# Level-1 and level-2 image patches transposed from the layout of the gathers, without a regrouping in device memory

## The chip, the cores and the metric

The kernel runs on one core of one Trainium2 chip. The metric is device time in microseconds (us) of one execution. The engines are PE (TensorE, matrix products), DVE (VectorE), ACT (ScalarE), POOL (GpSimd) and SP (SyncE, which here only issues transfers); each has its own instruction stream, and they meet through counting semaphores. Sixteen DMA engines carry the transfers that SP, ACT and POOL issue. SBUF is the on-chip memory of 128 partitions, PSUM (`BK` in the code, 8 banks) is where PE writes.

## The reference

The program is one vision tower: a three-level patch embedding, an attention block, and a top-2 mixture of 16 experts, for 16 images of 256 tokens with 192 features. The change lies in the patch embedding alone:

```python
def _level(x, idx, W, b, p, gp):                 # p = 1, 2, 4 for levels 0, 1, 2; gp = 16
    Bsz, C, H, _ = x.shape                       # 16 images, 3 channels, 64 x 64
    h = H // p
    t = x.reshape(Bsz, C, h, p, h, p).transpose(0, 2, 4, 3, 5, 1).reshape(Bsz, h * h, p * p * C)
    t = t[:, idx]                                # patches in the order of a Hilbert curve
    t = t.reshape(Bsz, h * h // gp, gp * p * p * C)   # 16 patches make a token
    return t @ W.T + b                           # 256, 64, 16 tokens a image, 64 features each
outs = [outs[0]] + [_interp_linear(o, n_tokens) for o in outs[1:]]   # 64 and 16 tokens to 256
y = jnp.concatenate(outs, axis=-1)
h = y @ Wf.T + bf                                # 192 features
h = h + attention(layernorm(h)); h = h + experts(layernorm(h))
```

## The kernel before

The program is written engine by engine; there is no scheduler. Each engine's block is a fixed list of instructions with hand-placed waits. It has a start-up (about the first 64 us), a pipeline over the 16 images (`over_images`: embedding, attention, router), and the experts (`moe_*`), whose weights are streamed. The change touches the start-up only.

**Gathers (POOL, L1886 to L1913).** The host gives each level as rows, one per patch position, with all images side by side: `x2` has 256 rows of 16 x 48 numbers, `x1` 1024 rows of 16 x 12, `x0` 4096 rows of 16 x 3. POOL issues 42 indirect transfers of 128 rows each: 2 for level 2 (into `g2`), 8 for level 1 (`g1r`), then 32 for level 0 (`g0`; the prediction counts them as gathers 0 to 31). Between the level-0 gathers stand waits on other engines' progress, at gathers 9, 12, 17, 20, 24 and 29. After them POOL writes padding rows to the experts' slot table (L1915, L1918) and then serves the images. `g2` and `g1r` lie in the tile `pixels`, and `hrow`, which the results of all three levels fill, lies over them. ACT's first instruction of the image pipeline (L1396, tile `xs0`) waits for all 32 level-0 gathers.

**Regrouping (SP, L852 to L865).** A gather leaves each patch in a partition of its own. A token is 16 patches side by side, so SP stores `g2` to `g2_d` in device memory and loads it back as `x2r`, [token of an image x 768]; the same for `g1r` through `g1_d` into `g1`, [token x 16 patches x all images]. Each is a store, a wait for it, and a load:

```python
sp.dma_start(g1_d.rearrange("(p c) n -> p c n", p=P), g1r[:, :, :]).then_inc(s["st_g1"], 16)
sp.wait_ge(s["st_g1"], 16)
sp.dma_start(g1[:, :, :], g1_d.rearrange("(t g) n -> t g n", g=GP)).then_inc(s["ld_g1"], 16)
```

**Folded weights (PE `fold`, ACT `copies`).** Per level `W.T` is multiplied by its third of `Wf.T` once, so that a token goes to 192 features in one product: `w2f` (768 rows, as 6 chunks of 128), `w1f` (192 rows, 2 of 96), `w0f` (48 rows). PE transposes the raw weights, ACT copies them to `wT`, PE multiplies, ACT copies `w2f` and `w1f` back, DVE copies `w0f`, and the experts' first bias `b1r` is transposed on the way (`b1T`). One semaphore, `pe_wf`, tells that all of it stands in PSUM.

**Level 2, then level 1 (PE `level2`, `level1`).** PE transposes `x2r` (12 squares), ACT copies them to `x2Ts`, PE multiplies with `w2f`, DVE adds the bias (`o2s`), SP stores `o2s` to `o2_d` and reloads it token by token into `hrow` (L867, L871; `level_rows` in the trace). For level 1 DVE first reorders `g1` to `g1t` (L1579), PE transposes it (16 times), ACT copies to `x1Ts`, PE multiplies with `w1f`, ACT copies the products into `hrow` (L1329). In between ACT issues two transfers that write the experts' biases, 16 x 128 copies, to `bias_d` (L1320, L1321; `expert_biases` in the trace).

Of the kernel before, what the change touches and what calls it, by code (L numbers as in the profile page):

```python
# [15 lines left out]
def vit_tower(nc, x0, x1, x2, w0t, w1t, w2t, b012, wft, bf, idx0, idx1, idx2, w_qkv, w_out, b_out, ln_g, ln_b,  # L16
# [30 lines left out]
    NX1, NX2 = X1 // KH, X2 // P  # L47
    G1, B2 = GP // NX1, P // T2
    assert X0 + T2 + T1 == P
# [23 lines left out]
    g1_d = nc.dram_tensor("level1_patches", (idx1.shape[0], x1.shape[1]), fp32).ap()  # L73
    g2_d = nc.dram_tensor("level2_patches", (B, idx2.shape[0], C2), fp32).ap()
# [12 lines left out]
    with ctx:  # L87
# [22 lines left out]
        w2s = sb("w2s", [P, NX2, EM])  # L110
# [54 lines left out]
        g1 = carve(pixels, n_pixels)([T1, GP, B * C1])  # L165
# [14 lines left out]
        x2r = early([P, B // B2, X2])  # L180
        x2Ts = early([P, B // B2, NX2, P])
# [27 lines left out]
        g1t = under_qs([P, B // 2, X1])  # L209
        under_qs([P, B // 2, X1])  # L210
        padt2 = under_qs([P, PR, RW])
        x1Ts = under_qs([KH, B // 2, NX1, P])
        w2f = sb("w2f", [P, NX2, E])
# [101 lines left out]
        def hidden(t):  # L315

            if t < NEARLY:
# [8 lines left out]
                 "pe_wT act_wT pe_wf act_wf dve_wf dve_g1 dve_b pe_x2T_ act_x2T_ pe_o2 dve_o2 st_o2 ld_x2 ld_o2 pe_x1T_ act_x1T_ pe_o1 act_o1 st_g2 st_g1 ld_g1 st_qA0 st_qA1 st_qB0 st_qB1 ld_qk0 ld_qk1 ld_mx0 ld_mx1 pool_var1 pool_var2 pool_var3 pool_ln pool_h2 pool_r "  # L326
# [449 lines left out]
        def _(sp):  # L776
            sp.dma_start(i2[:, :], idx2.rearrange("(p c) -> p c", p=P)).then_inc(s["ld_idx2"], 16)
            sp.dma_start(i1[:, :], idx1.rearrange("(p c) -> p c", p=P)).then_inc(s["ld_idx1"], 16)
# [73 lines left out]
            by_image = g2_d.rearrange("b (p c) n -> c p b n", p=P)  # L852
            rows = g2_d.rearrange("(k b) (t g) n -> k (b t) (g n)", b=B2, g=GP)
# [26 lines left out]
        def _(pe):  # L880
# [6 lines left out]
            def fold():  # L887
                flat = BK[:, 0:2, :].rearrange("p b n -> p (b n)")
                for c in range(NX2):
                    transpose(flat[0:EM, c * P:(c + 1) * P], w2s[:, c, :], P)  # L890
# [16 lines left out]
                for c in range(FC):  # L907
                    last = transpose(BK[:, 7, c * NE:(c + 1) * NE], b1r[:, c * P:(c + 1) * P], NE)
# [1220 lines left out]
```

## Time and profile before

| | |
|---|---|
| time, 3 runs | 771.8, 772.93, 776.13 us; median 772.93 |
| the profiled execution | 775.13 us; its span, first to last instruction, 773.4 |
| PE, DVE, ACT, POOL busy | 90%, 59%, 48%, 50% of the span |
| mean granted clock of PE | 0.973 |
| the 32 level-0 gathers | first starts at 15.7 us, last at 62.0 |

The times include about 1.7 us that lie outside the span. Places below are us from the span's start. A gather's row shows the time that POOL took to issue it, not when its rows had landed.

### The profile page before, as it was taken

The page shows a single profiled execution, that of the slowest core. Times are in us where ns is not written, and L with a number is a line of the kernel's source. Part 1 is how long each engine was busy: PE and PEld are TensorE (multiplying, and loading weights), DVE is VectorE, ACT ScalarE, POOL GpSimd, SP SyncE. Part 2 cuts the span into 40 slices and gives each one's busy share as a digit, 9 for nine tenths or more (in the row PEclk, how much of TensorE's full clock was granted, in tenths as well). Part 3 has the DMA queues.
Part 4 walks back from the last instruction along what each step waited for, and adds up shares of the span by engine and source line. Part 5 has one row for each costly group of instructions (what it writes and reads, how often), then busy time and mean ns, then how long its engine had stood idle before and what let it go on. Part 6 is the DMA issues. An engine that isn't in the chain of part 4 may idle for free.

```text
span 773.4 us, 22570 instructions
## 1 busy us (share of the span) xinstructions
PE 699.7 (90%) x7799; PEld 604.3 (78%) x7799; DVE 455.0 (59%) x1321; ACT 367.9 (48%) x882; POOL 389.2 (50%) x599
## 2 busy tenths in 40 slices
PE   3466799999999999999889889999999999999995
PEld 2355577777776777777567888999999999999995
DVE  7400356788888888888876555444444444443448
ACT  1121256676666666666565333343343353343353
POOL 7573222557777777777666534334334334334322
PEclk9987999999999999999899999999999999999998
DMA  8776444544444444444419542847527542569559
GB/s 185 170 120 183 113 90 108 122 99 105 113 104 108 105 112 115 109 109 110 110 50 262 159 120 79 218 147 201 165 57 202 161 122 82 152 181 281 155 208 338
DMA packets 96842, 110.76 MB, mean 143 GB/s; under 512 B 18465, under 2 KB 85106, under 8 KB 96434
## 3 DMA queue, kind: packets, MB, share of 16 engines
q1 hardware_dynamic: 79250, 79.64, 40.0%
q0 software_dynamic: 11792, 27.18, 11.6%
q10 hardware_dynamic: 5712, 2.79, 2.2%
q8 instruction: 52, 0.85, 0.5%
q14 instruction: 36, 0.29, 0.1%
HBM read 142.22 MB, written 33.96 MB: 228 GB/s over the span
## 4 chain that ended last, share of the span: by engine, by line
issue 40%; PE 17%; POOL 17%; DVE 13%; DMA 4%; POOLq 4%; SPq 3%; ACT 2%; DVEq 0%; another core or an unknown queue 0%; ACTq 0%
POOL pixels L766 5%; PE BK L884 4%; POOL slot_rows L1978 3%; PE BK L1019 3%; POOLq L765 3%; DVE negmax L1635 2%; PE BK L978 2%; POOL pair_rows L756 2%; POOL rs L1927 2%; PE BK L998 2%; POOL hr L1967 2%; DVE hr L750 1%; DVE hr L745 1%; PE BK L1030 1%; PE BK L950 1%
## 5 line engine op out<-in xcount | busy, mean ns | idle before, releaser
L544 ACT ACTIVATE pixels<-BK,shared 128x128 f32<-128x128 f32 x474 | 131.2, 375 | 196.4 <-PE BK L501 153.0
L501 PE MATMUL BK<-pixels,shared 64*128 64x128 f32 x2844 | 175.2, 274 | 4.8 <-DVE pixels L710 2.4
L756 POOL DMA_INDIRECT pair_rows<-pixels x79 | 78.6, 995 | 198.7 <-DVE pixels L719 174.6
L501 PEld LDWEIGHTS BK<-pixels,shared 64*128 64x128 f32 x2844 | 169.5, 188 | 8.5 <-issue 5.1
L520 PE MATMUL BK<-shared,pixels 64*128 64x192 f32 x1752 | 161.7, 331 | 1.9 <-DVE pixels L719 1.0
L520 PEld LDWEIGHTS BK<-shared,pixels 64*128 64x128 f32 x1752 | 144.2, 190 | 3.2 <-issue 3.1
L1635 DVE TENSOR_REDUCE negmax<-BK 128x6 f32<-128x1536 f32 x64 | 112.4, 1757 | 27.2 <-PE BK L998 24.7
L1376 ACT ACTIVATE shared<-BK 128x1536 f32<-128x1536 f32 x64 | 92.8, 1450 | 9.8 <-PE BK L1019 8.8
L1978 POOL DMA_INDIRECT slot_rows<-xr,adr x64 | 64.9, 1013 | 36.7 <-issue 13.6
L705 DVE TENSOR_TENSOR pixels<-pixels 128x1 int32<-128x1 f32 x60 | 9.6, 160 | 106.9 <-PE BK L487 106.9
L998 PE MATMUL BK<-shared 96*128 96x256 bf16 x384 | 55.2, 282 | 3.0 <-DMA shared<-qk_parts 1.7
L1019 PE MATMUL BK<-shared 99*128 99x256 bf16 x384 | 53.9, 278 | 0.8 <-ACT shared L1376 0.7
L1933 POOL TENSOR_TENSOR shared<-shared 128x512 bf16<-128x512 f32 (+1 forms) x32 | 29.2, 911 | 47.2 <-ACT shared L1357 46.5
L1030 PE MATMUL BK<-shared,v 128*32 128x256 f32 x768 | 51.2, 385 | 1.0 <-ACT oT L1382 1.0
L718 DVE TENSOR_TENSOR pixels<-BK,shared 128x192 f32<-128x192 f32 x73 | 26.1, 357 | 40.5 <-PE BK L520 40.2
L998 PEld LDWEIGHTS BK<-shared 96*128 96x128 bf16 x384 | 35.8, 100 | 14.6 <-DVE negmax L1635 5.0
L1019 PEld LDWEIGHTS BK<-shared 99*128 99x128 bf16 x384 | 35.7, 99 | 12.1 <-ACT shared L1376 4.3
L1911 POOL DMA_INDIRECT pixels<-x,i x32 | 31.9, 996 | 15.7 <-issue 9.5
L766 POOL DMA_DIRECT2D pixels<-slot_rows x64 | 37.1, 580 | 4.2 <-issue 4.1
L1382 ACT ACTIVATE oT<-BK 128x256 f32<-128x256 f32 x48 | 18.2, 382 | 39.5 <-PE BK L1030 39.5
L1927 POOL TENSOR_TENSOR rs<-var,mhalf 128x2 f32<-128x2 f32 x48 | 34.1, 710 | 3.8
L1595 DVE BATCH_NORM_STATS2 st<-hr 128x6 f32 (+1 forms) x64 | 19.5, 348 | 27.9 <-ACT hr L1402 27.9
(245 smaller groups left out, 1099.1 us busy)
## 6 DMA issues: line engine op xcount, KB each, us to landing
shared<-ew SPq DMA_DIRECT2D x150, 288.0 KB
shared<-ew SPq DMA_DIRECT2D x75, 576.0 KB
shared<-qk_parts SPq DMA_DIRECT2D x112, 96.0 KB
shared<-expert_biases SPq DMA_DIRECT2D x75, 99.0 KB
pixels<-slot_rows POOLq DMA_DIRECT2D x64, 104.0 KB
qk_parts<-shared SPq DMA_DIRECT2D x32, 192.0 KB, 2.0
shared<-qk_parts SPq DMA_DIRECT2D x16, 288.0 KB
shared<-pair_rows SPq DMA_DIRECT2D x12, 384.0 KB, 8.0
```

Source lines behind the costliest of these rows:

```text
L501: last = nc.tensor.matmul(hidden(t)[h * HC + c], w1h[w][rows, (k + h) % NK, c * P:(c + 1) * P], xtT[p][rows, k, :], start=(c == 0 and k == ...
L520: last = nc.tensor.matmul(Y[h], hT[p][rows, c * P:(c + 1) * P], w2b[w][rows, c, :], start=(c == 0), stop=(c == FC - 1))
L544: last = nc.scalar.activation(hT[p][:, c * P:(c + 1) * P], hidden(t)[c], ACT.Gelu, bias=bias[w][:, c:c + 1])
L756: nc.gpsimd.indirect_dma_start(pair_d, bass.IndirectOffsetOnAxis(t_dst[:, t:t + 1], 0), ysum[t % NB][:, :], None).then_inc(s[f"m_sc{t % NB ...
L766: nc.gpsimd.dma_start(xt[t % NB][:, :], slot_d[ds(at, P), :]).then_inc(s[f"m_f{t % NB}"], 16)
L998: last = nc.tensor.matmul(S[:, a, t * T:(t + 1) * T], qs[p][0:KS, h, t * P:(t + 1) * P], ks[p][0:KS, h, :], start=True, stop=True)
L1019: last = nc.tensor.matmul(dst[:, a, t * T:(t + 1) * T], ks[p][:, h, t * P:(t + 1) * P], qs[p][:, h, :], start=True, stop=True)
L1030: last = nc.tensor.matmul(dst[32 * a:32 * a + 32, 0:T], v[p][:, t, GU * g + a, :], pT[:, GU * g + a, t * T:(t + 1) * T], start=(t == 0), s ...
L1376: nc.scalar.activation(pT[:, HU * u:HU * u + HU, :], src[:, :, :], ACT.Exp).then_inc(s["act_exp"], 1)
L1635: nc.vector.tensor_reduce(negmax[:, :, HU * u:HU * u + HU].rearrange("p t h -> p h t"), S[:, :, :].rearrange("p a (t k) -> p a t k", t=TT) ...
L1927: nc.gpsimd.tensor_tensor(rs[:, :], var[:, :], mhalf[:, :], ALU.pow).then_inc(done, 1)
L1978: nc.gpsimd.indirect_dma_start(slot_d, bass.IndirectOffsetOnAxis(adr[p][:, k, t:t + 1], 0), xr[p][:, t, k, :], None).then_inc(s[f"st_id{p} ...
```

## The change

The two device-memory buffers and the six transfers through them are gone. Instead each patch's numbers are turned where they lie:

* Level 2: ACT reorders `g2` to `g2t`, [patch pair's partition x image x 96], 96 numbers being two neighbouring patches. PE transposes `g2t` image by image (16 of them, in two halves `images2`), ACT copies each half to `x2Ts`, [96 x (image, token) x 8]. A token's 768 numbers are now 8 chunks of 96, so `w2f` has 8 chunks of 96 rows. The left operand of a product steps through `x2Ts` by 8 numbers.
* Level 1: `idx1` is loaded by two transfers, so that 8 patches of a half token land in one partition. One DVE copy makes `g1t`, [half token x image x 96]; PE transposes it (16 times) straight into pairs of images; ACT copies in two halves.
* `pe_wf` fires twice: after the folded weights of levels 2 and 1, and after the rest. `b1T` is copied by DVE, and ACT issues the bias transfers behind its copies of level 1.
* `g2t`, `x1Ts` and `g1t` get other places in the tile `shared`; POOL's waits stand at gathers 9, 12, 16, 20, 25 and 28.

```diff
-    NX1, NX2 = X1 // KH, X2 // P
+    NX1, NX2 = X1 // KH, X2 // KH
...
         def _(sp):
             sp.dma_start(i2[:, :], idx2.rearrange("(p c) -> p c", p=P)).then_inc(s["ld_idx2"], 16)
-            sp.dma_start(i1[:, :], idx1.rearrange("(p c) -> p c", p=P)).then_inc(s["ld_idx1"], 16)
+            for c in range(NX1):
+                sp.dma_start(i1[c * T1:(c + 1) * T1, :], idx1.rearrange("(t h g) -> h t g", h=NX1, g=G1)[c]) \
+                    .then_inc(s["ld_idx1"], 16)
...
-            sp.wait_ge(s["ga2"], 16 * (T2 * GP // P))
-            for c in range(T2 * GP // P):
-                sp.dma_start(by_image[c], g2[:, c, :].rearrange("p (b n) -> p b n", n=C2)).then_inc(s["st_g2"], 16)
             for dst, src in behind_rows:
                 sp.dma_start(dst, src).then_inc(s["ld_const"], 16)
-            sp.wait_ge(s["st_g2"], 16 * (T2 * GP // P))
-            for k in range(B // B2):
-                sp.dma_start(x2r[:, k, :], rows[k]).then_inc(s["ld_x2"], 16)
-            sp.wait_ge(s["ga1"], 16 * (T1 * GP // P))
-            sp.dma_start(g1_d.rearrange("(p c) n -> p c n", p=P), g1r[:, :, :]).then_inc(s["st_g1"], 16)
-            sp.wait_ge(s["st_g1"], 16)
-            sp.dma_start(g1[:, :, :], g1_d.rearrange("(t g) n -> t g n", g=GP)).then_inc(s["ld_g1"], 16)
             sp.wait_ge(s["dve_o2"], 1)
...
+            def images2(h):
+                if h:
+                    pe.wait_ge(s["act_wf"], 1)
+                else:
+                    pe.wait_ge(s["act_g2"], 1)
+                for b in range(h * B2, (h + 1) * B2):
+                    last = transpose(BK[0:KH, b // 4, b % 4 * P:(b % 4 + 1) * P], g2t[:, b, :], P)
+                last.then_inc(s["pe_x2T_"], 1)
...
             def level2():
...
+                images2(1)
+                pe.wait_ge(s["dve_g1"], 1)
+                for h in range(2):
+                    if h:
+                        pe.wait_ge(s["act_wf"], 2)
+                        pe.wait_ge(s["dve_wf"], 1)
+                    for b in range(h * B2, (h + 1) * B2):
+                        pair = BK[0:KH, 4 + b // 4, :].rearrange("p (k c a t) -> p k c a t", k=2, c=NX1, a=2)
+                        last = transpose(pair[:, b % 4 // 2, :, b % 2, :], g1t[:, b, :], P)
+                    last.then_inc(s["pe_x1T_"], 1)
                 for k in range(B // B2):
+                    pe.wait_ge(s["act_x2T_"], k + 1)
                     for c in range(NX2):
-                        last = nc.tensor.matmul(BK[:, 7, k * E:(k + 1) * E], x2Ts[:, k, c, :], w2f[:, c, :],
+                        last = nc.tensor.matmul(BK[:, 0, k * E:(k + 1) * E], x2Ts[:, k * P:(k + 1) * P, c], w2f[:, c, :],
                                                 start=(c == 0), stop=(c == NX2 - 1))
...
             def copies():
+                act.wait_ge(s["ga2"], 16 * (T2 * GP // P))
+                nc.scalar.activation(g2t[:, :, :].rearrange("p b (c n) -> p c b n", n=C2),
+                                     g2[:, :, :].rearrange("p c (b n) -> p c b n", n=C2), ACT.Copy).then_inc(s["act_g2"], 1)
...
+            dve.wait_ge(s["ga1"], 16 * G1)
+            nc.vector.tensor_copy(g1t[:, :, :].rearrange("p b (g c) -> p g b c", c=C1),
+                                  g1r[:, :, :].rearrange("p g (b c) -> p g b c", c=C1)).then_inc(s["dve_g1"], 1)
             lanes()
```

On POOL the 32 level-0 gathers keep their number; rows stand with the instruction's line, its operands and what it waits for. Before, from gather 8 on (`pixels<-x,i 128x48` is a level-0 gather, `x8` that eight follow):

```order
L1911 DMA pixels<-x,i 128x48 x8
L1911 DMA pixels<-x,i 128x48 [waits dve_wf,act_wf]
L1911 DMA pixels<-x,i 128x48 x2
L1911 DMA pixels<-x,i 128x48 [waits act_x2T_]
L1911 DMA pixels<-x,i 128x48 x4
L1911 DMA pixels<-x,i 128x48 [waits dve_g1]
L1911 DMA pixels<-x,i 128x48 x2
L1911 DMA pixels<-x,i 128x48 [waits act_x1T_]
L1911 DMA pixels<-x,i 128x48 x3
L1911 DMA pixels<-x,i 128x48 [waits dve_o2]
L1911 DMA pixels<-x,i 128x48 x4
L1911 DMA pixels<-x,i 128x48 [waits ld_o2]
```

The same place on POOL after the change:

```order
L1908 DMA pixels<-x,i 128x48 x8
L1908 DMA pixels<-x,i 128x48 [waits act_x2T_]
L1908 DMA pixels<-x,i 128x48 x2
L1908 DMA pixels<-x,i 128x48 [waits dve_wf]
L1908 DMA pixels<-x,i 128x48 x3
L1908 DMA pixels<-x,i 128x48 [waits act_x1T_]
L1908 DMA pixels<-x,i 128x48 x3
L1908 DMA pixels<-x,i 128x48 [waits dve_o2]
L1908 DMA pixels<-x,i 128x48 x4
L1908 DMA pixels<-x,i 128x48 [waits act_o1]
L1908 DMA pixels<-x,i 128x48 x2
L1908 DMA pixels<-x,i 128x48 [waits ld_o2]
```

Gather 9 waits for ACT's first half of level 2 instead of for the folded weights, the wait for `dve_g1` is gone, one for level 1's products (`act_o1`) has come, and the wait for the reloaded level-2 rows stands before gather 28 instead of 29.

On ACT, the start-up's list before (`wT`, `w2f`, `w1f`, `b1T` are weights, `shared` holds `x2Ts` and `x1Ts`):

```order
L1307 ACTIVATE wT<-BK 64x1008 [waits pe_wT]
L1310 ACTIVATE w2f<-BK 128x1152 [waits pe_wf]
L1312 ACTIVATE w1f<-BK 96x384
L1314 ACTIVATE b1T<-BK 128x96
L1317 ACTIVATE shared<-BK 128x1536 [waits pe_x2T_]
L1320 DMA expert_biases<-b1T 128x16x6 [waits act_wf]
L1321 DMA expert_biases<-eb 2048x1x192
L1324 ACTIVATE shared<-BK 96x2048 [waits pe_x1T_]
```

And after:

```order
L1299 ACTIVATE shared<-pixels 128x2x16x48 [waits ga2]
L1302 ACTIVATE wT<-BK 64x1008 [waits pe_wT]
L1305 ACTIVATE w2f<-BK 96x1536 [waits pe_wf]
L1308 ACTIVATE w1f<-BK 96x384
L1312 ACTIVATE shared<-BK 96x1024 [waits pe_x2T_] x2
L1317 ACTIVATE shared<-BK 96x1024 [waits pe_x1T_] x2
L1321 DMA expert_biases<-b1T 128x16x6 [waits dve_wf]
L1322 DMA expert_biases<-eb 2048x1x192
```

The reordering copy of level 2 stands first, and the two bias transfers have moved from between the copies of level 2 and level 1 to behind both.

## Rows read from the trace of the kernel before

**Rows 1.** Timeline of POOL: start, duration (us), line, operands, [idle before it <- what ended that].

```profile
15.68 0.94 POOL L1911 DMA_INDIRECT pixels<-x,i  x1 [0.30 <-issue]
...
25.68 1.16 POOL L1911 DMA_INDIRECT pixels<-x,i  x1 [0.30 <-issue]
33.07 0.95 POOL L1911 DMA_INDIRECT pixels<-x,i  x1 [6.23 <-DVE w0f L1575]
...
35.58 1.56 POOL L1911 DMA_INDIRECT pixels<-x,i  x1 [0.30 <-issue]
37.44 1.73 POOL L1911 DMA_INDIRECT pixels<-x,i  x1 [0.30 <-issue]
...
61.98 0.95 POOL L1911 DMA_INDIRECT pixels<-x,i  x1 [0.30 <-issue]
```

**Rows 2.** Timeline of ACT; ACTq is ACT issuing a transfer.

```profile
30.35 1.13 ACT L1310 ACTIVATE w2f<-BK 128x1152 f32<-128x1152 f32 x1 [15.24 <-remote]
31.38 0.48 ACT L1312 ACTIVATE w1f<-BK 96x384 f32<-96x384 f32 x1
34.83 1.45 ACT L1317 ACTIVATE shared<-BK 128x1536 f32<-128x1536 f32 x1 [2.84 <-PE BK L884]
34.84 0.47 ACTq L1320 DMA_DIRECT2D expert_biases<-b1T  x1
39.12 1.87 ACT L1324 ACTIVATE shared<-BK 96x2048 f32<-96x2048 f32 x1 [2.84 <-PE BK L884]
...
64.45 0.28 ACT L1396 ACTIVATE xs<-pixels 128x96 f32<-128x96 f32 x1 [8.39 <-DMA pixels<-x,i]
```

**Rows 3.** Timeline of PE; one transpose is one record, one other product two.

```profile
12.05 1.49 PE L884 MATMUL BK<-ident,w2s 128*64 128x128 f32 x6 [12.05 <-issue]
...
15.17 4.21 PE L897 MATMUL BK<-wf,wT 64*128 64x192 f32 x12 [1.09 <-issue]
19.17 1.48 PE L901 MATMUL BK<-wf,wT 64*96 64x192 f32 x4
20.58 0.88 PE L903 MATMUL BK<-wf,wT 64*48 64x192 f32 x4
...
23.60 0.82 PE L884 MATMUL BK<-ident,b1r 16*128 16x16 f32 x6
32.00 2.80 PE L884 MATMUL BK<-ident,shared 128*128 128x128 f32 x12 [7.57 <-ACT b1T L1314]
37.16 1.93 PE L884 MATMUL BK<-ident,shared 128*96 128x128 f32 x16 [2.37 <-DVE shared L1579]
38.92 4.07 PE L930 MATMUL BK<-w2f,shared 128*128 128x192 f32 x24
```

**Rows 4.** Timeline of SP; SPq is SP issuing a transfer.

```profile
1.33 0.42 SPq L778 DMA_DIRECT2D i<-idx  x1
...
28.57 0.46 SPq L865 DMA_DIRECT2D pixels<-level_patches  x1
43.61 0.37 SPq L867 DMA_DIRECT2D level_rows<-shared  x1
52.23 0.79 SPq L871 DMA_DIRECT2D pixels<-level_rows  x2
```

**Rows 5.** Timeline of DVE.

```profile
35.05 1.96 DVE L1579 COPY shared<-pixels 64x1536 f32<-64x1536 f32 x2 [2.77 <-DMA pixels<-level_patches]
37.12 1.93 DVE L1585 COPY pixels<-w0f 48x1536 f32<-48x1536 f32 x2
43.03 0.56 DVE L1588 TENSOR_TENSOR shared<-BK,hbias 128x384 f32<-128x384 f32 x1 [3.98 <-PE BK L930]
```

**Rows 6.** DMA queues (packets, MB, share of 16 engines), 43.6 to 48 us; q10 ACT's, q0 POOL's.

```profile
q10 hardware_dynamic: 849, 0.65, 114.7%
q0 software_dynamic: 26, 0.02, 3.6%
```

**Rows 7.** DMA queues, 54 to 54.5 us; q1 is SP's.

```profile
q1 hardware_dynamic: 116, 0.08, 51.5%
```

More of the change, by code:

```diff
@@ L109, in vit_tower @@
         w1s = sb("w1s", [KH, NX1, EM])
[L110 removed]
+        w2s = sb("w2s", [P, X2 // P, EM])
         wf = sb("wf", [EM, 3, E])
@@ L179, in vit_tower @@
         qs, ks = [early([KM, HEADS, T], bf16)], [early([KM, HEADS, T], bf16)]
-        x2r = early([P, B // B2, X2])
-        x2Ts = early([P, B // B2, NX2, P])
+        x2Ts = early([KH, B * T2, NX2])
+        early([P, 2 * B // B2 * X2 - B * T2 * NX2])
         o2s = early([P, B // B2, E])
@@ L900, in fold @@
                     at = X2 + c * KH
-                    nc.tensor.matmul(BK[0:KH, 5, c * E:(c + 1) * E], wT[:, at:at + KH], wf[:, 1, :], start=True, stop=True)
+                    last = nc.tensor.matmul(BK[0:KH, 6, c * E:(c + 1) * E], wT[:, at:at + KH], wf[:, 1, :], start=True, stop=True)
+                last.then_inc(s["pe_wf"], 1)
+                images2(0)
                 for p in range(2):
-                    nc.tensor.matmul(BK[LV0[p], 6, 0:E], wT[:, X2 + X1:X2 + X1 + X0], wf[:, 0, :], start=True, stop=True)
+                    nc.tensor.matmul(BK[LV0[p], 7, 0:E], wT[:, X2 + X1:X2 + X1 + X0], wf[:, 0, :], start=True, stop=True)
@@ L904, in fold @@
                 pe.wait_ge(s["dve_b"], 1)
                 for l in range(3):
-                    last = nc.tensor.matmul(BK[:, 6, E:2 * E], brep[:, l, :], wf[:, l, :], start=(l == 0), stop=(l == 2))
+                    last = nc.tensor.matmul(BK[:, 7, E:2 * E], brep[:, l, :], wf[:, l, :], start=(l == 0), stop=(l == 2))
                 for c in range(FC):
-                    last = transpose(BK[:, 7, c * NE:(c + 1) * NE], b1r[:, c * P:(c + 1) * P], NE)
+                    last = transpose(BK[:, 7, 2 * E + c * NE:2 * E + (c + 1) * NE], b1r[:, c * P:(c + 1) * P], NE)
@@ L914, in level2 @@
                 for k in range(B // B2):
+                    pe.wait_ge(s["act_x2T_"], k + 1)
                     for c in range(NX2):
-                        at = k * NX2 + c
-                        last = transpose(BK[:, at // 4, at % 4 * P:(at % 4 + 1) * P], x2r[:, k, c * P:(c + 1) * P], P)
-                last.then_inc(s["pe_x2T_"], 1)
-                pe.wait_ge(s["dve_wf"], 1)
-                pe.wait_ge(s["dve_g1"], 1)
-                for b in range(B // 2):
-                    for c in range(NX1):
-                        at = b * NX1 + c
-                        last = transpose(BK[0:KH, 3 + at // 4, at % 4 * P:(at % 4 + 1) * P],
-                                         g1t[:, b, c * KH:(c + 1) * KH], P)
@@ L926, in level2 @@
-                last.then_inc(s["pe_x1T_"], 1)
-                pe.wait_ge(s["act_x2T_"], 1)
-                for k in range(B // B2):
-                    for c in range(NX2):
-                        last = nc.tensor.matmul(BK[:, 7, k * E:(k + 1) * E], x2Ts[:, k, c, :], w2f[:, c, :],
+                        last = nc.tensor.matmul(BK[:, 0, k * E:(k + 1) * E], x2Ts[:, k * P:(k + 1) * P, c], w2f[:, c, :],
                                                 start=(c == 0), stop=(c == NX2 - 1))
```

85 lines of the change are left out of this document (38 added, 47 removed).

## Prediction

> **What bounds the kernel now.** The change touches only the first 64 us, so I read there what the image pipeline waits for, and then what had held that back. ACT's first instruction of the pipeline (`xs`, L1396) starts at 64.45 after 8.39 us of idling, and what ended the wait is a gather [rows 2]. The last of the 32 level-0 gathers is issued at 61.98 [rows 1]. So the end of the start-up is the end of POOL's train of gathers, and everything else counts only where POOL waits for it.
>
> The train has a pace: 0.94 of work and 0.30 of idling, a start every 1.25 us [rows 1]. From the first at 15.68, gather 31 would start at 15.68 + 31 x 1.25 = 54.4. It starts 7.5 us later. The rows say where: gather 8, at 25.68, takes 1.16 instead of 0.95 (0.2); gather 9 comes after 6.23 of idling instead of 0.30 (5.9); and two gathers take 1.56 and 1.73 (1.4 more), both while DVE runs its reordering and filling copies from 35.05 to 39.05 [rows 1, 5]. Together 7.5.
>
> Next, what gather 9 waited for: `act_wf` and `dve_wf`, the folded weights. PE's last product behind `pe_wf` ends at 23.60 + 0.82 = 24.42 [rows 3], yet ACT starts the copy only at 30.35, and the profile names no engine for that ("remote") [rows 2]. 5.9 us lie between PE's end and ACT's start; I call it the late release. The rows show that it happened, not why. None of the regrouping transfers is what gather 9 waits for. They set the later steps: the load of `g1` is issued at 28.57, DVE reorders at 35.05, PE transposes level 1 from 37.16, and the level-2 store leaves at 43.61 [rows 3 to 5].
>
> **The change, part by part.** Durations are from the profiled execution, and places are in its span.
>
> *SP.* One index transfer more costs about 0.47 (0.42 and a gap) on everything SP issues behind it [rows 4]; PE's start on the raw weights moves from 12.05 to 12.5. The six regrouping transfers go, and with them the path over 28.57 and 35.05.
>
> *PE up to the first `pe_wf`.* The level-2 fold has 16 records instead of 12; 12 took from 15.17 to 19.17, 0.333 each [rows 3]. It runs 15.64 to 20.97. Level 1's four take the 1.41 from 19.17 to 20.58, so the first `pe_wf` comes at 22.4. The first eight new transposes cost 0.233 each as at 32.00 (2.80 / 12), to 24.3; the remaining weights take the 3.84 from 20.58 to 24.42, so the second `pe_wf` comes at 28.1. The 0.12 of the row at 37.16 (1.93 / 16) is the other bound of a transpose.
>
> *ACT.* Its new reordering copy of `g2` moves 1536 columns, like L1317 (1.45), and must end before the copy of `wT` may start, about 14.6: ACT idles there now, so it costs nothing as long as level 2's gathers have landed by 13. Then `w2f`, 1536 columns, 1.45: 22.4 to 23.9; `w1f` 0.48; the first half of `x2Ts`, 0.94 (half of L1324's 1.87) [rows 2], to 25.3. Gather 9 now waits for this one and would be reached at 25.68 + 1.16 + 0.30 = 27.1: 1.8 to spare. The stall of 5.9 goes, if the first `pe_wf` is not late by more than 1.8.
>
> *The rest of PE and ACT.* From 28.1 PE has 24 transposes without a transfer to wait for: at 0.233 they end at 33.7, at 0.12 at 31.0. ACT's last copy of 0.94 ends 34.6 or 32.0, and the bias transfers leave right behind it; before they left at 34.84 [rows 2]. I take 34.7, since the row nearest in time, at 32.00, is the slow one. DVE's one copy of `g1` (0.98, half of L1579) stands ahead, so the lengthening of 1.4 falls to about 1.1. Level 2's 32 records at 0.17 (4.07 / 24) [rows 3] end at 39.1, and with DVE's 0.56 [rows 5] the store leaves at 39.8 instead of 43.61. The waits of gathers 12, 16, 20 and 25 are met 1 to 2 us before POOL is there (gather 16 at 35.9 needs 34.6; gather 20 at 41 needs 39.8; gather 25 at 47 needs level 1's products, 39.1 + 5.4, and ACT's copies, about 45.6).
>
> *The wait that is next.* Gather 28 needs the level-2 rows back in `hrow`; unhindered it starts at about 52.0. Before, the store left at 43.61 and the reload at 52.23, 8.6 us later [rows 4]: while ACT's bias copies ran (q10 at 114.7% of the engines from 43.6 to 48) q1 has no row at all [rows 6], and the reload was still moving in 54 to 54.5 [rows 7]. If the bias copies leave at the same time as before, 34.7, and the store again gets nothing until they are done, the reload again lands at 54.5, however early the store left. Gather 28 then starts about 0.5 later, at 55.0 (an estimate for the landing and POOL's waking), and gather 31 at 55.0 + 3 x 1.25 = 58.75. Against 61.98 that is 3.2 us less. After gather 31 nothing changes: the padding rows and the images follow as before.
>
> The sum: 775.13 - 3.2 = 771.9 for the profiled execution's own time (773.4 of span and 1.7 around it). That execution lies 2.2 above the median of the runs, 772.93; on the median the sum is 769.7, which is my number. The bounds of the term: bias copies leaving at 32.0 instead of 34.7 give 2.7 more, at 36.5 (a first `pe_wf` late by 2) 1.8 less: 767.0 to 771.5. About 0.5% (3.9 us) is what a measurement of this kernel can tell from no change.
>
> **The rivals.**
>
> *The store slips in between the bias copies.* It now leaves 3.8 us earlier. POOL's queue got 3.6% from 43.6 to 48 [rows 6], so another queue is served now and then. If the store is served in one of these gaps, the reload is home before 52 and nothing holds the train: gather 31 starts at 61.98 - 5.9 - 0.3 = 55.8, 6.2 us earlier: 766.7. The Trainium skill (DMA: Bandwidth & Descriptors, section Queues, rings and completion order) says that a DMA engine goes round its queues packet by packet, a packet being at most 64 descriptors; by it the store would be served in the gap and 766.7 would stand. The 4.4 us without a row of q1 agree with it only if such a packet of q10 lasts that long. Against this rival stands the left operand of level 2, which now steps through `x2Ts` by 8 numbers. No row shows a strided weight load; taken at twice the 0.17 per record, the 32 end at 44.6, the store leaves at 45.3, later than before, and the held case stands. The Trainium skill (SBUF — State Buffer, section Door 1: The DMA port swizzle) says that reads which cross to a new line of 16 bytes at each element pay a penalty, and 8 numbers are 32 bytes; by it the forecast stands. No row here bears it out.
>
> *Nothing to give back.* The late release has no engine behind it in the profile. If the timed runs mostly lack it, their trains already end near 56 and the held reload makes the new one end at 58.75: 772.6 if the store slips in, 775.6 if not. For it: the runs reach down to 771.8, 3.3 below the profiled execution. Against it: one of three lies above that execution, at 776.13.
>
> *Slower.* The late release comes again, but behind the second `pe_wf` and the level-1 transposes, which now stand ahead of the bias copies. Each 5.9 there moves the bias copies, the reload and gather 28: one, 28.1 to 34.0, brings them to about 38.3 and the train's end to 62.4, no gain; from two on (44.2) it ends at 68.2, 6.2 later, 779. It decides from 38.0 on. The DMA engines are lighter loaded in that stretch without the regrouping, which speaks against it.
>
> **How the numbers follow.** The forecast (held once, 767.0 to 771.5) has 0.44, the store slipping in (about 766.7) 0.22, nothing to give back (772.6 to 775.6) 0.27, slower 0.07. The range from 766.3 to 774.8 leaves out the slower case, the far end of the third and a little below. Faster by over 0.5% means below 769.1: the second case, and four tenths of the first, 0.40; slower the last case, 0.07; the rest, 0.53, is no change that can be told.
>
> **What would show it.** POOL's gather 9 at about 27.1 with 0.30 of idling: the stall is gone; a gap there with ACT's first half of `x2Ts` as its end: the late release lives on. The next gap at gather 28, ended by the reload, with SP's reload about 52: held; no gap and a reload before 49: slipped in. The bias copies leaving at 34.7, the level-2 products taking 0.17 a record, and one long gather beside DVE's copy of `g1` test the terms. The prediction is wrong if the pipeline's first `xs` starts where it did (64.4), or if it moves to 61.2 and the time does not follow.

## The result and the profile after

The change made the kernel slower: 777.53 us (median of 42 runs) against 772.14 (42 runs of the kernel before on the same chips), a ratio of 1.0068, 95% interval 1.0052 to 1.0084. The forecast was 769.7, with a chance of 0.07 for slower by over 0.5%: it is wrong in value and in sign. The profiled execution took 777.34 us with a span of 775.6, at a granted clock of 0.976 of full speed; before it was 0.973, so the clock is not the cause. Every ratio here compares the faster runs of two kernels, which in the sitting of the first four experiments leaves out 7 of 23 runs of the kernel before; over all runs there the kernel before with one wait added has medians of 774.77 against 773.85, a ratio of 1.0012 where the table below gives 1.0059.

The same views as ahead of the prediction, now of the kernel after. POOL's train of level-0 gathers, its long rows and its holds (start, duration, then the idle time before it and what ended it):

```profile
23.20 1.83 POOL L1908 DMA_INDIRECT pixels<-x,i  x1 [0.30 <-issue]
...
26.58 0.95 POOL L1908 DMA_INDIRECT pixels<-x,i  x1 [0.31 <-issue]
33.06 1.59 POOL L1908 DMA_INDIRECT pixels<-x,i  x1 [5.54 <-ACT shared L1312]
...
52.47 0.94 POOL L1908 DMA_INDIRECT pixels<-x,i  x1 [0.30 <-issue]
58.77 0.95 POOL L1908 DMA_INDIRECT pixels<-x,i  x1 [5.35 <-ACT pixels L1327]
...
66.27 0.95 POOL L1908 DMA_INDIRECT pixels<-x,i  x1 [0.31 <-issue]
```

The last gather starts at 66.27 where it was 61.98 [rows 1]. From 15.69, 31 steps of 1.25 give 54.4. Gather 6, beside DVE's copy of `g1`, takes 0.88 too long; gather 9 is held 5.24 too long and takes 0.64 too long; gather 25 is held 5.05 too long: 66.2. So the stall of gather 9 is still there, and a hold that the kernel before did not have has come at gather 25.

ACT in the same stretch:

```profile
30.06 1.45 ACT L1305 ACTIVATE w2f<-BK 96x1536 f32<-96x1536 f32 x1 [13.97 <-remote]
...
46.53 0.98 ACT L1327 ACTIVATE pixels<-BK 64x384 f32<-64x384 f32 x2 [9.33 <-PE BK L931]
54.34 0.98 ACT L1327 ACTIVATE pixels<-BK 64x384 f32<-64x384 f32 x2 [6.83 <-issue]
56.51 1.99 ACT L1327 ACTIVATE pixels<-BK 64x384 f32<-64x384 f32 x4 [1.19 <-remote]
68.82 0.28 ACT L1394 ACTIVATE xs<-pixels 128x96 f32<-128x96 f32 x1 [10.32 <-DMA pixels<-x,i]
```

PE's products that these copies wait for:

```profile
21.37 1.48 PE L897 MATMUL BK<-wf,wT 64*96 64x192 f32 x4
...
35.97 7.89 PE L923 MATMUL BK<-w2f,shared 96*128 96x192 f32 x32
43.70 5.36 PE L931 MATMUL BK<-w1f,shared 96*128 96x192 f32 x32
```

PE ends the last product behind the first `pe_wf` at 22.85, and ACT starts `w2f` at 30.06: the late release is 7.2 us long, where it was 5.9 [rows 2, 3]. PE ends the level-1 products at 49.06, and ACT gets the last ones at 56.51: 7.5 us late. Gather 25 waits for just these copies. The regrouping transfers are gone, and the DMA engines are little used while `w2f` is late. The stretch from 18 to 30 us in the kernel before and in the kernel after (length, busy time and count for PE, its weight loads, DVE, ACT and POOL, then granted clock, DMA share and GB/s):

```profile
18.00:30.00 12.00, 6.42 (x25) 4.70 (x23) 4.93 (x23) 0.00 (x0) 6.83 (x7) 1.00 0.83 236
```

```profile
18.00:30.00 12.00, 10.45 (x39) 7.84 (x38) 7.33 (x27) 0.00 (x0) 7.50 (x7) 1.00 0.15 25
```

The DMA share falls from 0.83 to 0.15, and the release is no earlier for it.

The image pipeline's first `xs` moves from 64.45 [rows 2] to 68.82, by 4.4 us; the span grew by 2.2, the median by 5.4. One span alone varies by some us further on; a table below sets the start of the images against the times of all runs.

DVE shows that more than PE's news is late. These small steps each wait for a semaphore that DVE itself raised:

```profile
25.69 0.15 DVE L1560 TENSOR_SCALAR lane_i<-pid 128x1 int32<-128x1 f32 x1 [0.79 <-remote]
27.11 0.15 DVE L1561 TENSOR_SCALAR lane_i<-lane_i 128x1 int32<-128x1 int32 x1 [1.27 <-DVE lane_i L1560]
27.82 0.15 DVE L1562 CAST lane<-lane_i 128x1 f32<-128x1 int32 x1 [0.55 <-DVE lane_i L1561]
29.22 0.16 DVE L1563 SCALAR_TENSOR_TENSOR lane<-lane,pid 128x1 f32<-128x1 f32 x1 [1.24 <-DVE lane L1562]
29.92 0.16 DVE L1564 SCALAR_TENSOR_TENSOR lane<-lane 128x1 f32<-128x1 f32 x1 [0.54 <-DVE lane L1563]
30.11 0.15 DVE L1565 TENSOR_SCALAR lane<-pid 128x1 f32<-128x1 f32 x1
```

While POOL issues gathers, and until 2.4 us after its stop at 27.53, the steps lie 0.70 or 1.40 us apart; from 29.92 on they follow each other within 0.2. ACT was told of `w2f` at that moment, 30.06.

The lateness is not there from the start. POOL issues gathers at the same pace from 2.92 on, and yet in the kernel after ACT's copy of `wT` starts 0.04 us behind PE's last transpose (14.76 + 0.28), and DVE's casts 0.03 behind its own fills, whose semaphore they wait for (20.90 + 1.63). POOL goes on at 33.06, and at 43.90 DVE still starts its bias add 0.04 behind PE's last level-2 product (35.97 + 7.89):

```profile
14.76 0.28 PE L871 MATMUL BK<-ident,w0s 48*64 48x48 f32 x1
```

```profile
15.08 1.00 ACT L1302 ACTIVATE wT<-BK 64x1008 f32<-64x1008 f32 x1 [3.19 <-PE BK L871]
```

```profile
20.90 1.63 DVE L1527 MEMSET xr<- 128x832 f32 x2
22.56 0.38 DVE L1531 CAST tri<-tri 128x128 bf16<-128x128 f32 x1
...
43.90 0.56 DVE L1586 TENSOR_TENSOR shared<-BK,hbias 128x384 f32<-128x384 f32 x1 [10.06 <-PE BK L923]
```

The news that is late falls due at 22.85 and from 45 on. So the train runs for a while, 10 to 20 us in these rows, before news comes late; what builds up in that time no run here shows.

SP's store of the level-2 rows and their reload:

```profile
44.48 0.38 SPq L855 DMA_DIRECT2D level_rows<-shared  x1
53.76 0.80 SPq L858 DMA_DIRECT2D pixels<-level_rows  x2
```

The store left 0.9 later than before, not 3.8 earlier, and the reload 1.5 later [rows 4]. Gather 28 starts at 62.52, long after the reload, and is not held.

### The profile page after: what moved, and what is told of

It is laid out like the page before. It is cut to its first block, busy times and chain, and to the rows that moved or that the text cites. A ratio compares the mean times of both kernels' runs of the same rounds, so it can differ in the third digit from the quotient of the medians.

```text
span 775.6 us, 22595 instructions
## 1 busy us (share of the span) xinstructions
PE 704.7 (91%) x7815; PEld 608.7 (78%) x7815; DVE 454.2 (59%) x1321; ACT 369.9 (48%) x884; POOL 389.3 (50%) x599
## 4 chain that ended last, share of the span: by engine, by line
issue 37%; PE 20%; POOL 17%; DVE 12%; POOLq 4%; DMA 3%; ACT 3%; another core or an unknown queue 2%; SPq 1%; DVEq 0%; ACTq 0%
POOL pixels L764 5%; PE BK L871 4%; POOL slot_rows L1975 3%; PE BK L1011 3%; POOLq L763 3%; DVE negmax L1633 2%; POOL pair_rows L754 2%; PE BK L970 2%; POOL rs L1924 2%; PE BK L990 2%; POOL hr L1964 2%; PE BK L1022 2%; PE BK L499 1%; DVE hr L748 1%
## 5 line engine op out<-in xcount | busy, mean ns | idle before, releaser
L1633 DVE TENSOR_REDUCE negmax<-BK 128x6 f32<-128x1536 f32 x64 | 112.4, 1757 | 27.9 <-PE BK L990 25.5
L1011 PE MATMUL BK<-shared 99*128 99x256 bf16 x384 | 54.5, 280 | 0.8 <-ACT shared L1374 0.7
L716 DVE TENSOR_TENSOR pixels<-BK,shared 128x192 f32<-128x192 f32 x73 | 26.1, 357 | 46.0 <-PE BK L518 43.9
L1930 POOL TENSOR_TENSOR shared<-shared 128x512 bf16<-128x512 f32 (+1 forms) x32 | 29.2, 911 | 46.2 <-ACT shared L1355 45.4
```

Of the source, the lines that this page charges most:

```text
L1011: last = nc.tensor.matmul(dst[:, a, t * T:(t + 1) * T], ks[p][:, h, t * P:(t + 1) * P], qs[p][:, h, :], start=True, stop=True)
L1633: nc.vector.tensor_reduce(negmax[:, :, HU * u:HU * u + HU].rearrange("p t h -> p h t"), S[:, :, :].rearrange("p a (t k) -> p a t k", t=TT) ...
```

## The experiments

**Theory after the result.** While POOL issues its train, news between engines (a semaphore that one raises and another waits for) comes late, and it passes when POOL stops. Then a wait in the train that depends on such news costs a stop of 5 to 6 us wherever it stands, and the change added one. **Rivals:** the level-1 arithmetic itself is late; ACT's bias copies on the DMA engines hold things up; the release has a time of its own near 30 us; the traffic of the gathers, not their issue, is what disturbs.

### The waits alone

In the kernel after, the new wait taken out:

```diff
-                    if at == 25:
-                        pool.wait_ge(s["act_o1"], 4)
```

> The changed kernel without POOL's wait for act_o1 before gather 25; all else as changed. Theory (the new wait sits behind ACT's level-1 products, which are told late, and holds the gather train 5.05 us longer than its pace): gathers 25 to 27 go on at 1.25 us, gather 28 then waits for the reloaded level-2 rows, which landed at 57.0 in the changed kernel; last gather at about 61, against 66.3 and 62.0, so 5 us less than the changed kernel, about the time of the kernel before (ratio to before 0.998 to 1.002). Rival (the loss is in the images or in the 96-row level 2, not in the train): within 1 us of the changed kernel, ratio 1.006 or more.

The same two lines added to the kernel before (its gather 25 has no wait):

> The kernel before with one wait added: POOL waits for act_o1 before gather 25. Theory: ACT's last level-1 copy ended at 56.06 in the kernel before and gather 25 started at 54.48, so the train ends about 2 us later (64 instead of 62): ratio 1.002 to 1.004. Rival: no change, ratio 1.000.

All six waits between the level-0 gathers taken out, of the kernel after and of the kernel before:

> The changed kernel with none of the six waits between POOL's level-0 gathers. Theory (waits in the train are the whole loss): the last gather is issued at about 56 and the images start when the level-2 rows are reloaded and PE has passed them, about 60 to 61 instead of 68.8: 6 to 8 us less than the changed kernel, ratio to before 0.994 to 0.998. Rival (the gathers themselves delay what the other engines tell each other, so that without the pauses level 2 and level 1 end later): the train ends at 56, but PE waits for the level-2 rows until 65 or later, ratio 1.00 or more.

> The kernel before with none of the seven waits between POOL's level-0 gathers. Theory: last gather at about 56 instead of 62, PE goes on when ACT's level-1 copies are told (56 before), images start at about 60: 4 to 5 us less, ratio 0.993 to 0.996. Rival as for the changed kernel without waits: level 1 ends later than before, ratio 1.00 or more.

The ratios of all kernels stand in one table below: 1.0085 and 1.0059 for the first two, 1.0373 and 1.0303 without any wait. In the kernel before with the wait, POOL's gather 25:

```profile
58.32 0.94 POOL L1913 DMA_INDIRECT pixels<-x,i  x1 [3.87 <-ACT pixels L1329]
```

In the kernel after without it, ACT's last copies of the level-1 products:

```profile
65.98 1.99 ACT L1327 ACTIVATE pixels<-BK 64x384 f32<-64x384 f32 x4 [8.93 <-remote]
```

In the kernel after without any wait, POOL's last gather and ACT's `w2f`:

```profile
55.28 0.94 POOL L1896 DMA_INDIRECT pixels<-x,i  x1 [0.30 <-issue]
```

```profile
46.87 1.45 ACT L1305 ACTIVATE w2f<-BK 96x1536 f32<-96x1536 f32 x1 [31.28 <-remote]
```

The added wait alone moves the start of the images in the kernel before by 3.9 us, where the whole change moves it by 4.4. In the time it is less sure: the interval of the ratio reaches from 1.7 to 7.3 us. But taking it out of the kernel after gave nothing back: the train ended at 62.0, and the level-1 products were then told only at 65.98, after the train's end, with PE done at 49.8. There my expectation fell. Without any wait the train ends earliest of all (55 to 56 us) and the kernel is slowest: `w2f` starts at 46.87, in the kernel before at 62.62. The waits, which I had read as costs, are the stops in which the news passes. A stop is not the only way: at 46.87 POOL was still issuing, and its last gather started at 55.28.

### The bias copies, the place of the stop, the stride

ACT's two bias transfers moved behind its copies of the level-1 products; gather 9's wait moved to gather 5; both; and the level-2 patches laid out by chunk, which ACT's copy out of PSUM then reorders:

```diff
-                    if at == 9:
+                    if at == 5:
                         pool.wait_ge(s["act_x2T_"], 1)
```

```diff
-        x2Ts = early([KH, B * T2, NX2])
+        x2Ts = early([KH, NX2, B * T2])
...
-                        ... x2Ts[:, k * P:(k + 1) * P, c], w2f[:, c, :],
+                        ... x2Ts[:, c, k * P:(k + 1) * P], w2f[:, c, :],
```

> The changed kernel with ACT's two bias transfers moved behind ACT's copies of the level-1 products. Theory: these transfers hold the DMA engines from about 36 to 51 us and stand on ACT ahead of the copies that gather 25 waits for; without them ACT takes the level-1 products when PE is done with them (49.06 in the changed kernel), gather 25 is not held, the train of gathers ends near 61 instead of 66.3, the first copy of the following stage starts near 63 instead of 68.8, and the time falls by about 6 us, to about 771. Rival: the products are told late because the gathers run, whatever the DMA engines do; then gather 25 stands held at 52 to 59 us as it did, and the time stays within 1 us of the changed kernel's.

> The changed kernel with the wait for the first transposed level-2 rows moved from gather 9 to gather 5 on POOL. Theory: what PE has finished at 22.85 us reaches ACT only some 2.5 to 3 us after POOL stops issuing gathers, wherever it stops; POOL then stops near 22 to 23 us instead of 27.5, ACT's w2f copy starts near 25 to 26 us instead of 30.06, the chain of level 2 and level 1 runs 4 to 5 us earlier, gather 25 is not or hardly held, and the start-up ends 3 to 5 us earlier. Rival: the release has its own time (near 30 us); then w2f starts near 30 as before, gather 5 stands held for 8 to 9 us instead of 5.5, and the start-up ends no earlier or some 3 us later.

> Both edits together: bias transfers behind the level-1 copies, and the first wait at gather 5. Theory: the train of gathers has one hold of 3 to 5 us and none at gather 25, so it ends near 59 to 61 us, and the time is some 6 to 8 us below the changed kernel's, near 770. Rival (neither edit frees the release): within 1 us of the changed kernel.

> The changed kernel with the level-2 patches laid out by chunk in SBUF, so that PE loads each chunk's 128 columns side by side instead of eight elements apart; ACT's copy out of PSUM does the reordering. Expected: the 32 level-2 products take about 0.17 us each (5.4 to 5.6 us) instead of 0.245 (7.89 us), and ACT's two copies take 0.9 to 1.5 us instead of about 1.0. If gather 25 is held by the level-1 products' arithmetic, the 2.4 us come back in the time; if it is held by when the products are told to ACT, the time stays within 1 us of the changed kernel's.

Measured: ratios of 1.0124, 1.0081, 1.0127 and 1.0073; none regains anything, and the later bias copies cost more. First ACT with the bias copies later, then POOL and ACT with the stop at gather 5, then PE's level 2 with the contiguous layout:

```profile
56.15 0.98 ACT L1323 ACTIVATE pixels<-BK 64x384 f32<-64x384 f32 x2 [8.15 <-remote]
...
73.13 0.28 ACT L1394 ACTIVATE xs<-pixels 128x96 f32<-128x96 f32 x1 [13.99 <-DMA pixels<-x,i]
```

```profile
20.69 0.95 POOL L1908 DMA_INDIRECT pixels<-x,i  x1 [0.30 <-issue]
27.37 0.95 POOL L1908 DMA_INDIRECT pixels<-x,i  x1 [5.73 <-ACT shared L1312]
...
51.75 0.95 POOL L1908 DMA_INDIRECT pixels<-x,i  x1 [0.30 <-issue]
59.21 0.95 POOL L1908 DMA_INDIRECT pixels<-x,i  x1 [6.51 <-ACT pixels L1327]
```

```profile
24.36 1.45 ACT L1305 ACTIVATE w2f<-BK 96x1536 f32<-96x1536 f32 x1 [8.84 <-remote]
...
55.95 3.00 ACT L1327 ACTIVATE pixels<-BK 64x384 f32<-64x384 f32 x6 [8.89 <-remote]
```

```profile
36.66 5.37 PE L923 MATMUL BK<-w2f,shared 96*128 96x192 f32 x32
```

The bias copies are not what holds the products: without them they are still told at 56.15, and gather 25 is held 6.07. Moved, the copies run under the last gathers, whose rows then land late: `xs` starts 6.2 us after the last gather's issue (66.89 to 73.13), against 2.5 in the kernel before (61.98 to 64.45 [rows 1, 2]).

The release has no time of its own: POOL stops at 21.64, and `w2f` starts at 24.36, 5.7 us earlier than with the stop at 27.53. The chain behind it runs 3 us earlier, PE ends level 1 at 46.2, and still nothing is gained: the products are told at 55.95, 3.3 us after POOL stopped for gather 25. So the level-1 arithmetic is not late either. The contiguous layout says the same: it takes level 2 from 7.89 to 5.37 us (0.168 a record), PE ends level 1 at 47.2, and gather 25 is held 5.18. Its ratio, 1.0073, cannot be told from 1.0068.

### What in the gathers

Gathers of 32 rows instead of 128 and no waits; and no gathers at all:

```diff
-                    nc.gpsimd.indirect_dma_start(g0[:, c, g, :], None, x0, ...
+                    nc.gpsimd.indirect_dma_start(g0[0:32, c, g, :], None, x0, ...
```

```diff
-                    nc.gpsimd.indirect_dma_start(g0[:, c, g, :], None, x0, ...
+                    nc.gpsimd.memset(g0[:, c, g, :], 0.0).then_inc(s["ga0"], 16)
```

> The changed kernel without any wait between the level-0 gathers, and with gathers of 32 rows instead of 128; the other 96 rows are filled with zeros by DVE at the start, so the output is not the reference's. It asks what holds the news: the number of gather instructions or the rows they issue. If the rows count: POOL's time for one falls well below 0.94 us and w2f starts within 1 to 2 us of PE's last product behind it (about 23 to 26), where the same kernel with 128 rows started it at 46.87. If the instructions count: w2f starts only when the train is over, whenever that is.

> The changed kernel with each of the 32 level-0 gathers replaced by a plain fill with zeros of the 48 columns that it would write; the level-0 patches are left out of the result. If the gathers hold the news: w2f starts within about 0.5 us of PE's last product behind it (22.8 to 23.3, where it started at 30.06), DVE's own steps follow each other at 0.2 us or less instead of the 0.7-us grid, and the level-1 products are copied within 1 us of PE's end. If something else in this stretch holds it: w2f starts near 30 us again.

One run each: 799.1 and 763.25 us. First POOL's last gather of 32 rows, ACT and PE; then, without gathers, PE, ACT and DVE:

```profile
52.52 0.87 POOL L1899 DMA_INDIRECT pixels<-x,i  x1 [0.30 <-issue]
```

```profile
57.10 1.45 ACT L1305 ACTIVATE w2f<-BK 96x1536 f32<-96x1536 f32 x1 [41.34 <-remote]
```

```profile
30.49 0.18 PE L871 MATMUL BK<-ident,b1r 16*128 16x16 f32 x1 [2.62 <-issue]
33.29 0.18 PE L871 MATMUL BK<-ident,b1r 16*128 16x16 f32 x1 [2.62 <-issue]
```

```profile
20.96 1.48 PE L897 MATMUL BK<-wf,wT 64*96 64x192 f32 x4
```

```profile
22.48 1.45 ACT L1305 ACTIVATE w2f<-BK 96x1536 f32<-96x1536 f32 x1 [6.80 <-PE BK L897]
```

```profile
24.39 0.15 DVE L1561 TENSOR_SCALAR lane_i<-lane_i 128x1 int32<-128x1 int32 x1
24.59 0.15 DVE L1562 CAST lane<-lane_i 128x1 f32<-128x1 int32 x1
```

With a quarter of the rows a gather still takes 0.87, and `w2f` starts at 57.10, after the train: in this one run the number of gather instructions counts, not their rows. Without them ACT starts `w2f` 0.04 us after PE's last product behind it (20.96 + 1.48), DVE's steps lie 0.2 apart, and ACT's last copy of the level-1 products starts 0.04 after PE's end, at 45.26. That the train of gathers holds the news is shown: without it nothing here is late. POOL stands idle at its first wait in the run without them, from 16.2 to 25.5, so that run does not part gathers from other long work on POOL.

What inside the chip does it stays open, and "news" is too narrow a word. PE's small transposes, between which the program has no wait, also come 2.80 us apart beside the gathers of 32 rows. In the kernel after without waits, six of the transposes of `g1t`, again with no wait between them, come one by one from 51.75 on, 1.4 to 2.8 us apart; the first two are:

```profile
51.75 0.37 PE L871 MATMUL BK<-ident,shared 128*96 128x128 f32 x1 [1.44 <-issue]
53.85 0.37 PE L871 MATMUL BK<-ident,shared 128*96 128x128 f32 x1 [1.73 <-issue]
```

So instructions that wait for no semaphore start late too, and which of the two is behind the other is not known. Loading of instructions in these stretches is ruled out: the queues that carry them moved no packet from 16 to 31 us in the kernel after, nor from 48 to 63 us in this one.

### Short stops

POOL fills a few columns of a tile that is not yet in use, ahead of some gathers: six times 512 columns, sixteen times 256; the early wait for `w2f` alone, with the contiguous layout; and mixtures with that layout.

```diff
+                    if at % 5 == 2:
+                        nc.gpsimd.memset(fill, 0.0)
```

```diff
+                    if at == 5:
+                        pool.wait_ge(s["act_wf"], 1)
```

> The changed kernel with a small fill of 512 columns on POOL (estimate 0.5 us, from DVE's 2.83 us for 3328 columns) ahead of gathers 2, 7, 12, 17, 22 and 27; every wait stays. Theory: news between engines is let through when POOL stops issuing gathers, and many short stops serve as well as one long one; then what PE finished at 22.85 is told soon after, w2f starts near 24 instead of 30.06, gathers 9 and 25 are held by under 2 us each, the six fills cost about 3 us, and the train of gathers ends near 60 instead of 66.3: a time of about 771. Rival: only a stop of 2.5 us or more lets the news through (each stop seen so far took 2.5 to 3.3 us until something was told); then gathers 9 and 25 are held as before and the fills come on top: about 780.

> The same with a fill of 256 columns (estimate 0.3 us) ahead of every second gather, 16 in all, 5 us together. Theory: news passes in time all along, holds at 9 and 25 vanish, the train ends near 61 and the time is near 772. Rival: the holds stay and the fills come on top, about 782.

> The changed kernel with contiguous level-2 patches and one more wait: gather 5 waits for ACT's w2f copy (not for the transposed rows); the wait of gather 9 for those stays. If the first stop only has to be long enough for the news to pass, POOL stops at 21.6, is told near 26 (w2f's copy starts 24.4 in the run with the wait moved to gather 5), and gather 9 is not held again: the train then ends some 1.5 us earlier than there if gather 25 is held for 5 to 6 us again, near 65, and the time is about 776. If gather 9 is held again for 2 us or more, there is no gain.

> The changed kernel with contiguous level-2 patches, gather 5 waiting for ACT's w2f copy, and fills of 512 columns on POOL ahead of gathers 11, 15, 19, 23 and 27 (each cost the train 0.40 us in the run with six fills: 16.93 to 18.58 is 1.65 us where 1.25 is the rule). Theory: the first hold is about 4.2 us (26.10 in the run with the wait for w2f), the level-1 products are told before gather 25 is due, which is not held, and the train's last gather starts near 15.7 + 31 x 1.25 + 4.2 + 5 x 0.4 = 60.6 us: 2.4 us before the run with six fills (63.0) and 1.4 us before the kernel before (61.98); a time of 771 to 772.5. Rival: with the products ready earlier, the fills stand at the wrong places, gather 25 is held for 3 us or more, and the time is 774 to 777.

> The changed kernel with contiguous level-2 patches and fills alone: 512 columns ahead of gathers 2, 11, 15, 19 and 23, and 1536 columns (estimate 1.6 us from 0.55 us for 512) ahead of gather 6, where PE's last product behind the first release falls (22.8). Theory: a stop of 1.6 us at that place lets the release through by about 25 us, gather 9 (due near 28.8) is hardly held, gather 25 not at all, and the last gather starts near 15.7 + 38.8 + 1.5 + 5 x 0.4 = 58.0: a time near 769, below both kernels. Rival: 1.6 us is too short (2.5 to 3.3 us passed until news was told in every stop so far), w2f starts near 30 us again, gather 9 is held until 33 and the last gather starts near 62 to 63: about 775.

> The kernel with the early wait for w2f and the five fills, without gather 25's wait for the level-1 products. Theory: the hold of 3.17 us goes from the train, its last gather starts near 60.7 (63.89 there, 61.98 in the kernel before); the level-1 products, told at 54.76 at the latest there, are told before 60 because the fills go on; the first copy of the following stage starts near 63 (66.28 there, 64.45 before), and the time is 1 to 2 us below the kernel before: about 770. Rival: without the hold the last product is told only after the train, at 63 or later, PE and the next stage start later for it, and the time is at or above that of the kernel with the wait (ratio 1.0015 to before).

> The same, and gather 5 waits for PE's products behind w2f themselves rather than for ACT's copy of them, so POOL goes on some 1.6 us earlier (24.3 instead of 25.99) if POOL is told when ACT was (24.27). Theory: the last gather starts near 59, the following stage near 61.5, the time 2 to 3 us below the kernel before: about 769. Rival: POOL is told of PE's end at once (22.7), the stop is 0.7 us long, ACT is not told before 30, gather 9 is held until 33, and the time is that of the kernel with fills alone (ratio 1.0017).

The image pipeline starts on PE with the first transpose of `xs`, at 64.79 in the kernel before. The times of all kernels against that start (us; the start is read from one trace each, and the last column is the ratio less 1, times 772.5):

| kernel | images start | shift | ratio to before | time |
|---|---|---|---|---|
| after | 69.15 | +4.4 | 1.0068 [1.0052, 1.0084] | +5.3 |
| after, no wait at 25 | 71.38 | +6.6 | 1.0085 [1.0048, 1.0122] | +6.6 |
| before, wait at 25 added | 68.66 | +3.9 | 1.0059 [1.0022, 1.0095] | +4.6 |
| after, no waits | 90.39 | +25.6 | 1.0373 [1.0323, 1.0423] | +28.8 |
| before, no waits | 90.48 | +25.7 | 1.0303 [1.0248, 1.0358] | +23.4 |
| bias copies later | 73.47 | +8.7 | 1.0124 [1.0079, 1.0168] | +9.6 |
| stop at gather 5 | 69.56 | +4.8 | 1.0081 [1.0048, 1.0113] | +6.3 |
| both | 73.41 | +8.6 | 1.0127 [1.0086, 1.0168] | +9.8 |
| contiguous level 2 | 68.69 | +3.9 | 1.0073 [1.0040, 1.0107] | +5.6 |
| six fills | 65.82 | +1.0 | 1.0019 [0.9988, 1.0050] | +1.5 |
| sixteen fills | 69.17 | +4.4 | 1.0051 [1.0020, 1.0082] | +3.9 |
| early wait for `w2f` | 68.29 | +3.5 | 1.0049 [1.0014, 1.0083] | +3.8 |
| early wait, five fills | 66.62 | +1.8 | 1.0015 [0.9980, 1.0050] | +1.2 |
| fills, one of 1536 columns | 65.16 | +0.4 | 1.0017 [0.9986, 1.0049] | +1.3 |
| early wait, fills, no wait at 25 | 64.10 | -0.7 | 1.0007 [0.9979, 1.0036] | +0.5 |
| the same, waiting for PE | 62.60 | -2.2 | 0.9997 [0.9971, 1.0024] | -0.2 |

The times follow the start of the images in every kernel, within 3.2 us where it moves by 26 and within 2 us elsewhere; the two kernels whose images start earlier than before show no gain that can be told. ACT with six fills; then POOL and ACT with the fill of 1536 columns; then ACT and POOL of the last kernel:

```profile
30.01 1.45 ACT L1305 ACTIVATE w2f<-BK 96x1536 f32<-96x1536 f32 x1 [14.48 <-remote]
...
53.34 0.98 ACT L1327 ACTIVATE pixels<-BK 64x384 f32<-64x384 f32 x2 [1.92 <-remote]
```

```profile
23.23 1.40 POOL L1911 MEMSET hr<- 128x1536 f32 x1
```

```profile
29.89 1.45 ACT L1305 ACTIVATE w2f<-BK 96x1536 f32<-96x1536 f32 x1 [13.54 <-PE BK L871]
...
47.62 0.98 ACT L1327 ACTIVATE pixels<-BK 64x384 f32<-64x384 f32 x2 [1.86 <-remote]
```

```profile
24.55 0.94 POOL L1912 DMA_INDIRECT pixels<-x,i  x1 [2.94 <-remote]
```

```profile
24.32 1.45 ACT L1305 ACTIVATE w2f<-BK 96x1536 f32<-96x1536 f32 x1 [8.29 <-remote]
...
56.97 0.98 ACT L1327 ACTIVATE pixels<-BK 64x384 f32<-64x384 f32 x2 [6.78 <-remote]
```

The fills did half of what was expected. Six of 0.55 us cost the train 0.4 each and took away the hold at gather 25 (last copy 53.34): the loss falls from 5.3 to 1.5 us. With one of 1.40 us and the contiguous layout the copies come at 42.09 to 47.62, the last of them 1.7 after PE's end. But no fill moved `w2f`, which starts between 29.9 and 30.3 in all three kernels: there only a full stop helped, and a wait for PE's products alone took POOL from 21.6 to 24.55. The long fill did free DVE, whose small steps follow each other within 0.3 us from 26.56 to 27.38, so the engines are not held alike. Sixteen fills of 0.33 us left a hold of 3.28 at gather 25, and the early wait with five fills one of 3.17. How much of a stop is needed where is not settled. No version beats the kernel before; the last has the earliest images and a ratio of 0.9997, no difference that can be told. In it ACT's last copy of the level-1 products is 12.6 us late (56.97, with PE done at 44.36), but no gather waits for it, and the train ends later still.

## Why the prediction was wrong

*The bound.* Right for the two kernels: the start-up ends with the train, and the time follows it. Without the waits the late products end it instead: 65.98 against 62.0 for the train, with the wait at 25 taken out.

*"The stall of 5.9 goes, if the first `pe_wf` is not late by more than 1.8."* This step failed. PE was done at 22.85 (22.4 forecast), but the release came 7.2 us later. The rows had shown that the late release happened and not why; I let it go with PE's new order. It belongs to POOL's train: it passes when POOL stops, and POOL stops only at gather 9. Ending PE's work earlier could not free it; stopping POOL earlier did (24.36 with the stop at gather 5).

*"The waits of gathers 12, 16, 20 and 25 are met."* Failed at gather 25, which was held 5.05; against the kernel before this hold is more than the whole move of the train (4.3), as the stall of gather 9 is 0.7 shorter. The products were forecast for 45.6; PE had them at 49.06, because the chain began at 30 and level 2 was slower, and ACT got them at 56.51. The same lateness stood in the kernel before at its fourth copy, but no gather waited for it there. The kernel before with the wait added shows its price: 3.9 us at the start of the images.

*The mis-sized terms.* Level 2 took 0.247 a record (7.89 / 32) against 0.17. The prediction named this as unknown (0.34 at most). The Trainium skill (SBUF — State Buffer, section Door 1: The DMA port swizzle) says that reads which meet a new line of 16 bytes at each element pay a penalty, and the trace agrees, 7.89 us with 32 bytes between elements against 5.37 side by side. The bias copies left at 36.18, not 34.7, and the second index transfer cost 0.8 on SP, not 0.47, with PE's start on the raw weights 1.0 later (13.03).

*The hold at gather 28.* Not met, because gather 25 was held longer. Its premise holds: while ACT's bias copies ran, q10 moved 700 packets from 44.5 to 48 and q1, with the store issued at 44.48, none.

*The rivals.* The slower one had the right mechanism, the late release a second time behind the level-1 work, and the wrong place (bias copies and gather 28 instead of the products and gather 25); its chance of 0.07 came from the belief that lighter DMA traffic would prevent it. The release is as late with the DMA engines at 0.15 as at 0.83. The store did not slip in between the bias copies, and the rival with nothing to give back falls too: every trace of the kernel before, also with the wait added and without waits, has the late release.

## What to carry to other kernels

A gap that ends with "remote", with the producer long done, need not be the producer's: look at what else runs, and whether the gap ends when that stops, before crediting an earlier producer with it. Around a long train of indirect gathers, read each wait in the train both as a cost and as the stop in which other engines' news passes: take one out or add one alone, and look where the news then comes. A second wait on work that is done while the train runs cost 3.9 us of start-up here; count it as a full stop. Six stops of 0.55 us, one each 6.7 us, kept the last level-1 copy within 3.6 us of PE's end.

## What the runs showed of the hardware

* While POOL issues indirect gathers back to back, one each 1.25 us, news from PE, and from DVE to itself, is late: by 7.2 us for `w2f` in the kernel after, by 24.5 and 38.4 us without stops (kernel after, kernel before). PE's transposes that wait for nothing come 1.4 to 2.8 us apart there. After a stop in the train `w2f` and the last level-1 products came in 1.2 to 3.5 us; behind a train without stops `w2f` came 7.2 us after the last gather (kernel before, 55.4 to 62.6), while POOL's padding rows went out. With no gathers it takes 0.04 us.
* The lateness needs some time of train: news passed in 0.04 us at 15.1, 12 us into the first gathers, and at 43.9, 11 us behind a stop.
* A gather of 32 rows costs POOL 0.87 us, one of 128 rows 0.95.
* A gather issued beside DVE's copy of `g1` (0.95 us, 1536 columns) takes 1.83 instead of 0.95. The Trainium skill (SBUF — State Buffer, section SBUF: two separate sides) says that such a copy keeps POOL from writing its transfers' descriptors; the trace agrees: the gather ends at 25.03, 0.13 behind the copy (23.95 to 24.90), and is 0.88 longer.
